# Value products of two key blocks in one run, in every second unit of the token attention

**Profile.** The page is one execution under the profiler, slowest core; times in us unless marked ns, Lnnn a source line. Parts: engine busy times, 40 slices in busy tenths (PEclk is TensorE's granted clock), DMA queues, the critical chain, the costliest instruction groups (busy, mean ns, idle before and its releaser), DMA issues.

```text
span 706.5 us, 8326 instructions
## 1 busy us (share of the span) xinstructions
PE 542.6 (77%) x2697; PEld 331.8 (47%) x2697; DVE 452.8 (64%) x979; ACT 307.0 (43%) x438; POOL 284.8 (40%) x654
## 2 busy tenths in 40 slices
PE   4689899999778846332258864789999974999997
PEld 3456355454245534221143753445555433675576
DVE  6374788888071799999883555798888816310013
ACT  2433577776646421012435222356777662423321
POOL 4787768778868687878002001211122000000000
PEclk9978999999999965555579956799999997599999
DMA  8100030000040100000160000000000000000001
GB/s 231 25 7 23 6 122 6 5 6 4 5 151 4 47 3 2 1 2 0 35 235 1 1 0 0 1 0 1 1 0 1 1 0 1 1 1 0 1 0 34
DMA packets 16858, 17.07 MB, mean 24 GB/s; under 512 B 12000, under 2 KB 14800, under 8 KB 16336
## 3 DMA queue, kind: packets, MB, share of 16 engines
q10 hardware_dynamic: 3552, 9.76, 4.5%
q1 hardware_dynamic: 13264, 6.78, 3.6%
HBM read 14.84 MB, written 0.59 MB: 22 GB/s over the span
## 4 chain that ended last, share of the span: by engine, by line
PE 59%; DVE 24%; ACT 8%; issue 5%; DMA 2%; ACTq 1%; DVEq 0%
PE psum L540 9%; PE psum L530 9%; PE psum L582 8%; PE psum L564 8%; PE psum L514 7%; PE psum L355 5%; PE psum L595 4%; DVE nmx L1054 4%; DVE ws L1091 3%; ACT ws L1357 3%; DVE ws L1127 2%; DVE oT L1108 2%; DVE tmp L1133 2%; PE psum L476 1%; DMA ws<-in_skew_tail 1%
## 5 line engine op out<-in xcount | busy, mean ns | idle before, releaser
L1054 DVE TENSOR_REDUCE nmx<-psum 128x1 f32<-128x512 f32 x256 | 173.6, 689 | 48.1 <-PE psum L540 46.1
L1357 ACT ACTIVATE ws<-psum 128x1024 f32<-128x1024 f32 x128 | 130.3, 1023 | 60.2 <-PE psum L514 58.9
L540 PE MATMUL psum<-km,q 128*128 128x512 f32 x256 | 115.5, 461 | 16.0 <-DVE nmx L1054 9.6
L540 PEld LDWEIGHTS psum<-km,q 128*128 128x128 f32 x256 | 50.0, 198 | 87.5 <-DVE nmx L1054 55.6
L514 PE MATMUL psum<-q,km 128*128 128x512 f32 x256 | 82.1, 406 | 6.1 <-DVE xe L1018 4.3
L1497 POOL TENSOR_SCALAR km<-k_tmp,neg_lo 128x512 fp32r<-128x512 f32 x16 | 25.0, 1565 | 137.1 <-DVE k_tmp L1034 136.4
L530 PE MATMUL psum<-ws 128*32 128x512 f32 x512 | 68.4, 605 | 8.9 <-ACT ws L1357 6.3
L355 PE MATMUL psum<-tB,WB 96*128 96x512 f32 (+1 forms) x92 | 73.3, 797 | 0.0
L564 PE MATMUL psum<-tA,WA 128*128 128x512 f32 (+1 forms) x120 | 66.0, 632 | 7.3 <-ACT G L1468 4.6
L1468 ACT ACTIVATE G<-psum 128x512 f32<-128x512 f32 (+1 forms) x60 | 35.6, 596 | 69.7 <-PE psum L355 69.5
L582 PE MATMUL psum<-W,G 128*128 128x144 f32 (+1 forms) x480 | 61.9, 288 | 0.5 <-DVE XX L881 0.5
(11 more groups left out here) (230 smaller groups left out, 892.8 us busy)
## 6 DMA issues: line engine op xcount, KB each, us to landing
ws<-in_skew_w ACTq DMA_DIRECT2D x1, 2048.0 KB, 7.8
WA<-in_wa SPq DMA_DIRECT2D x1, 1818.0 KB, 12.7
G<-in_ada ACTq DMA_DIRECT2D x3, 592.0 KB, 5.7
W<-in_w SPq DMA_DIRECT2D x1, 1440.0 KB, 15.6
ws<-in_wb SPq DMA_DIRECT2D x1, 1363.5 KB, 8.9
WA<-in_wa ACTq DMA_DIRECT2D x1, 952.0 KB, 7.9
W<-in_w ACTq DMA_DIRECT2D x2, 360.0 KB, 10.3
W<-in_wb ACTq DMA_DIRECT2D x1, 714.0 KB, 5.4
```

The costliest lines, as they stand in the source:

```text
L540: pe.matmul(o, q1[:, i % 2, qt * 128:(qt + 1) * 128], km[:, i % 3, c, :], start=True, stop=True).then_inc(filled[k], 1)
L1054: dve.tensor_reduce(nmx[:, g % 2, part * 4 + c:part * 4 + c + 1], o, AX.X, ALU.max, negate=True).then_inc(empty(job), 1)
L1357: act.activation(Pb[:, buf], psum[:, 2 * pr:2 * pr + 2, :], ACT.Exp, scale=float(D) ** -0.5).then_inc(empty(job), 1)
```

**Timings so far.**

| | us |
|---|---|
| median of 3 runs (708.22 to 710.72) | 710.53 |
| profiled execution, its own time | 708.32 |
| profiled execution, span of the trace | 706.5 |
| TensorE busy, weight loads apart | 542.6 (77%) |
| VectorE busy | 452.8 (64%) |
| ScalarE busy | 307.0 (43%) |
| GpSimd busy | 284.8 (40%) |

**Task.**

```python
qkv = (h @ W_qkv + b_qkv).reshape(b, l, 3, 16, 9)
q, k, v = qkv[:, :, 0], qkv[:, :, 1], qkv[:, :, 2]
scores = einsum('blhd,bmhd->bhlm', q * 9 ** -0.5, k)
attn = softmax(scores, axis=-1)
o = einsum('bhlm,bmhd->blhd', attn, v).reshape(b, l, 144)
return o @ W_proj + b_proj
```

**Modification.** The value products of key blocks 0 and 1 are issued together in unit 0 of a later group, those of 2 and 3 in unit 2; units 1 and 3 have none. The ring of probability buffers has eight places instead of four; the new four lie in the tile `G`.

```diff
--- before.py
+++ after.py
@@ -143,7 +143,6 @@
         q2 = sb("q2", [128, 2, 512], F32R)
         ws = sb("ws", [128, 8192])
         Vh = ws[:, 0:4096].rearrange("p (t h d) -> p t h d", t=T, h=H)
-        Pb = ws[:, 4096:8192].rearrange("p (n s q) -> p n s q", n=4, s=2)
         mt = sb("mt", [128, 2, 512])
         nmx = sb("nmx", [128, 2, 16])
         mhi = sb("mhi", [128, 2, 16], F32R)
@@ -153,6 +152,8 @@
         G = sb("G", [128, B, 5, 512])
 
         Gf = G[:].rearrange("p b m q -> p (b m q)")
+        Pb = [a.rearrange("p (s q) -> p s q", s=2) for a in
+              [ws[:, 4096 + 1024 * k:5120 + 1024 * k] for k in range(4)] + [Gf[:, at:at + 1024] for at in (0, 1024, 2560, 3584)]]
         adaA = [Gf[:, 0:1184], Gf[:, 2368:3552], Gf[:, 3456:4640]]
         adaB = [Gf[0:32, 1184:2080], Gf[0:32, 3552:4448], ws[0:32, 7168:8064]]
         skA = ws[:, 0:4096]
@@ -515,21 +516,22 @@
                                      q2[:, i % 2, :], start=True, stop=True)
                 last.then_inc(filled[2 * half], 1)
 
-            def pv_mm(n, i, kb):
-
-                if kb == 0:
+            def pv_mm(n, i, pair):
+
+                if pair == 0:
                     if i == 0:
-                        for pair in range(T // 2):
-                            evacuated(pe, ("v", n, pair))
+                        for tiles in range(T // 2):
+                            evacuated(pe, ("v", n, tiles))
                     claim(("pv", n, i), 6)
-                unit = ((n // 2 * 8 + i) * 4 + kb) * 2
-                for pr in range(2):
-                    evacuated(pe, ("st", n, i, kb, pr))
-                for c in range(GR):
-                    pr, s = c % 2, c // 2
-                    last = pe.matmul(psum[32 * c:32 * c + 32, 6, :], Vh[:, (i // NG) * 4 + kb, (i % NG) * GR + c, :],
-                                     Pb[:, (unit + pr) % 4, s, :], start=(kb == 0), stop=(kb == 3))
-                if kb == 3:
+                for kb in (2 * pair, 2 * pair + 1):
+                    for pr in range(2):
+                        evacuated(pe, ("st", n, i, kb, pr))
+                for kb in (2 * pair, 2 * pair + 1):
+                    for c in range(GR):
+                        pr, s = c % 2, c // 2
+                        last = pe.matmul(psum[32 * c:32 * c + 32, 6, :], Vh[:, (i // NG) * 4 + kb, (i % NG) * GR + c, :],
+                                         Pb[(8 * i + 2 * kb + pr) % 8][:, s, :], start=(kb == 0), stop=(kb == 3))
+                if pair == 1:
                     last.then_inc(filled[6], 1)
 
             def mx_mm(n, i, qt, j):
@@ -633,8 +635,8 @@
                         if maxima:
                             mx_mm(n, *maxima, 2 * half)
                         if half == 0:
-                            if values:
-                                pv_mm(n, *values)
+                            if values and values[1] % 2:
+                                pv_mm(n, values[0], values[1] // 2)
                         elif part == 3 and 0 <= g - 2 < B * NG:
                             ot_mm(n, g - 2)
                         elif part == 0 and 0 <= g - 1 < B * NG:
@@ -1353,8 +1355,8 @@
                         if scores:
                             job = ("st", n, *scores, pr)
                             full(act, job)
-                            buf = (2 * (u - SCORES_AFTER) + pr) % 4
-                            act.activation(Pb[:, buf], psum[:, 2 * pr:2 * pr + 2, :], ACT.Exp,
+                            buf = (2 * (u - SCORES_AFTER) + pr) % 8
+                            act.activation(Pb[buf], psum[:, 2 * pr:2 * pr + 2, :], ACT.Exp,
                                            scale=float(D) ** -0.5).then_inc(empty(job), 1)
                         if part in (2, 3) and pr < MASKS_ON_ACT[n] // 2 and g + 1 < B * NG:
                             masks(n, g + 1, [part - 2 + 2 * pr])
```

**Effect.**

| | before | after |
|---|---|---|
| median, us | 709.65 (4 runs, 708.22 to 710.72) | 724.49 (4 runs, 721.27 to 725.04) |
| profiled execution, its own time, us | 708.32 | 724.65 |
| profiled execution, span, us | 706.5 | 722.9 |
| first layer, transposes of the maxima of groups 1 to 8, us | 52.28 to 177.01: 124.73 | 52.82 to 189.30: 136.48 |
| last layer, the same, us | 460.71 to 566.93: 106.22 | 473.83 to 584.90: 111.07 |

A forecast was written before the change was run, and what follows sets the result against it. The prediction took TensorE as the token attention's limit, VectorE close behind. Saving 0.66 us per group against waits of 0.7 and 0.6 us, one followed group gave +0.5 us, +8 us over 16 groups: 718 us, range 702 to 724 us.

The forecast's parts named there:

- The direction: Whole kernel: slower, 718 us; chance 0.62 of slower by over 0.5%, 0.14 within 0.5%, 0.24 faster by over 0.5%.
- the mechanism of the waits on VectorE: Token attention, units 1 and 3 without value products: TensorE waits on VectorE, about 0.6 us and 0.7 us.
- The saving: Value products, runs per group from four to two: about 0.66 us saved per group, 10.6 us over 16 groups.
- VectorE and TensorE waiting for each other in turn: TensorE waits in units 1 and 3; VectorE runs out of maxima in double runs: net +0.5 us per group.
- The forecast's own two waits: TensorE waits about 0.7 us in unit 3 and about 0.6 us in unit 1, behind the addition to q2.
- its sum: Following one group: about 16.1 us for 15.59 us, +0.5 us per group, +8 us over 16 groups.
- rows of the last: One group's 15.59 us, from 506.45 to 522.04 us, was the base for all 16 groups in both layers.
- drained maxima banks: Unit 3: VectorE busy 4.6 us, TensorE's part shrinks to about 2.3 us; with two maxima banks, TensorE waits about 0.7 us.

The follow-up runs named there:

- the relieved kernel with single runs: Kernel before, row maxima over the first 256 of 512 keys, two of the first layer's four masks moved from ScalarE to VectorE: 686.43 us, ratio 0.9679.
- the relieved kernels: Kernel before and changed kernel, both with row maxima over 256 of 512 keys and two first-layer masks moved to VectorE: 686.43 and 694.78 us.

**Why the time rose, and what the prediction had right and wrong.**

The change joined the value products of two key blocks in every second unit of the attention, and it made the kernel slower, 724.49 us for 709.65 us, because it left the other units too short. VectorE's work there (the row maxima, with the splitting of q and the addition to q2 in the same queue), and in the first layer ScalarE's masks, then held TensorE up for longer than the joining saved. The number that shows it: with the row maxima taken over half of the keys in both kernels alike, the joining cost 0.2 us per group of the last layer instead of 0.83 us; in the first layer, with two of the four masks moved to VectorE besides, 0.25 us instead of 1.15 us.

- The direction was forecast, slower, and the mechanism of the waits on VectorE too. The forecast was 718 us, with 702 to 724 us as range; the median of 724.49 us lies just beyond its upper end.
- The saving was priced rightly. A double run took 1.85 us where two single ones took 1.98 us, and the 0.20 us behind a run was paid half as often: 0.66 us per group, as forecast. The Trainium skill, in "TensorEngine Tiling (Array Packing)", section "Key Properties", says that a change of the tiling mode drains TensorE. The trace is in keeping with it: each 32-column run of heads between products of full width costs about 0.33 us beside its products.
- VectorE and TensorE waiting for each other in turn was forecast, with waits of 0.7 us in unit 3 and 0.6 us in unit 1, beside 0.66 us won. The step that failed is the size of that term. In the last layer 0.94 us were lost around unit 3 and 0.84 us around unit 1, and 0.29 us that TensorE had waited before at the end of unit 0 went away: 1.49 us of new waits, and a group went from 15.59 to 16.42 us (+0.83). The forecast's own two waits less its saving give +0.64 us per group; its sum took +0.5 us, from following one group.
- In the first layer a group went from 16.5 to 17.65 us (+1.15). The forecast priced both layers by rows of the last. In the first, ScalarE makes all four masks and TensorE already waited 0.87 us for the last of them before the change. The double run of unit 2 holds back the scores that ScalarE needs, and its chain of exponentials, copies and masks then runs for 5.65 us without a gap up to the next group's start, so the shorter unit 3 gained nothing there. Units 1 and 3 lost about as much as in the last layer (0.83 and 0.96 us); what is worse here is that TensorE had no wait at the end of unit 0 that could go away. With the double runs in the last layer alone the kernel took 713.70 us, and its first layer the 124.73 us of before.
- The start of the first layer was left out of the sum. There two group steps cost 6.9 us more (25.49 and 19.90 us before, 30.62 and 21.62 us after), the largest single piece of the loss. With the output transposes moved to another bank but the same double runs, those steps took 26.32 and 21.56 us, so some 4 us of it did not come with the double runs every time.
- Unit 3 was forecast to wait on drained maxima banks. The trace of the changed kernel shows two waits there, one just behind the other: the output transposes on the bank that VectorE's splitting of q frees, then the maxima. Moving the transposes to a bank that is free gave 725.73 us: no gain, since the maxima came as late as before. The Trainium skill, in "Perfetto Trace Analysis", section "Tensor Engine Instruction (MATMUL, LD_WEIGHTS)", says that VectorE and ScalarE work their queues strictly in order. The trace agrees: the splitting of q held up the maximum behind it for 0.74 us even after the bank was no longer needed.
- The ring of eight, with half of its buffers in another tile, was taken as free, and no cost of it can be seen: with it alone the kernel took 711.28 us, a ratio of 1.0021 whose interval holds 1.

What stays open: with the maxima halved, two masks moved and the output transposes in a free bank, the changed kernel's group took 15.38 us against 15.30 us of the relieved kernel with single runs, not 14.64 us. The trace names VectorE's addition to q2 around unit 1 (0.31 us) and its splitting of q in unit 3 (0.41 us) as the waits left over; that was read, not tested. How the relief in the first layer divides between maxima and masks was not tested either. And the relieved kernels' whole times, 686.43 and 694.78 us, differ by 8.35 us, while their attentions differ by 1.1 us in the traces; in the profiled executions 4.5 us lie behind the attention, at a lower granted clock (0.91 for 0.95), and the rest is in no trace.

**What to carry to other kernels.**

Joining two runs of a kind saves their start and end, but it also moves work: where two engines hand results to each other through two buffers, neither can work ahead by more than two, and a unit of work that loses its share is soon limited by the other engine. So price a regrouping unit by unit, with the slower of the engines in each, and do it for every stage that runs the same code: here one layer had a further wait, on a third engine, that the other layer's rows did not show. And when a wait is taken away, look in the same trace for the one that ends just before it.

**What the runs showed of the hardware that was not expected.**

The first double run of the changed kernel ran at the lower of TensorE's two clock levels. From 78.40 to 81.90 us the granted clock was 0.50 (1.2 GHz), and the run took 3.64 us for the 1.92 us of full clock. Just ahead of it TensorE had sat idle for 1.82 us:

```profile
76.84 1.19 PE L515 MATMUL psum<-q,km 128*128 128x512 f32 x2 [1.82 <-ACT km L1344]
77.83 0.63 PE L542 MATMUL psum<-km,q 128*128 128x512 f32 x1
78.39 3.64 PE L532 MATMUL psum<-ws 128*32 128x512 f32 x16
```

The pause alone does not explain it. With the output transposes in bank 6 and the same double runs, TensorE sat idle for 1.81 us at the same place, and the run took 1.92 us at a granted clock of 1.00:

```profile
74.51 0.70 PE L515 MATMUL psum<-q,km 128*128 128x512 f32 x2 [1.81 <-ACT km L1344]
75.05 0.40 PE L542 MATMUL psum<-km,q 128*128 128x512 f32 x1
75.38 1.92 PE L532 MATMUL psum<-ws 128*32 128x512 f32 x16
```

The kernel before had a pause of 1.80 us there too, and a granted clock of 1.00 from 74.90 to 77.70 us. The lower level cost 1.7 us on this one run; what decided the level stays open. Since the same run behind the same pause differed by this much between two executions, the steady groups are the safer measure here.
